# A mixture-of-experts MLP: 256-token jobs with weights stationary, changed to 128-token tiles with tokens stationary and weights streamed from a ring

**Profile.** One profiled execution on the slowest core, in us unless ns is written; L12 is line 12 of the kernel. 1 busy time (PEld: TensorE's weight loads), 2 busy tenths in 40 slices (PEclk: granted clock), 3 DMA queues, 4 the chain that ended last, 5 costly groups with the idle time before them and its releaser, 6 DMA issues.

```text
span 727.0 us, 17682 instructions
## 1 busy us (share of the span) xinstructions
PE 668.3 (92%) x4838; PEld 622.4 (86%) x4838; DVE 542.7 (75%) x1185; ACT 380.4 (52%) x1117; POOL 347.9 (48%) x374
## 2 busy tenths in 40 slices
PE   3997999999997689999998999999998999999983
PEld 2886888888886469999998999999998999999983
DVE  5554577777765836767677998899899989998971
ACT  2654878877884254322334555545454545454541
POOL 5343010100002570000044788887888888888863
PEclk9999899999999899999999999999999999999997
DMA  7448933232400111300026756655665656566512
GB/s 208 154 142 182 268 98 81 75 98 66 108 1 4 69 51 38 136 16 29 15 57 243 241 178 173 201 189 163 187 211 178 188 162 212 178 183 171 158 15 29
DMA packets 63983, 93.73 MB, mean 129 GB/s; under 512 B 6928, under 2 KB 52240, under 8 KB 63952
## 3 DMA queue, kind: packets, MB, share of 16 engines
q1 hardware_dynamic: 52336, 79.71, 34.6%
q0 software_dynamic: 8832, 12.06, 8.9%
q10 hardware_dynamic: 2784, 1.59, 0.9%
HBM read 76.30 MB, written 17.04 MB: 128 GB/s over the span
## 4 chain that ended last, share of the span: by engine, by line
PE 58%; issue 2%; DMA 1%; DVE 1%; ACT 0%; POOLq 0%; POOL 0%; SPq 0%; ACTq 0%; DVEq 0%
PE bank L993 12%; PE bank L994 12%; PE bank L995 12%; PE bank L1008 7%; PE bank L1010 6%; PE bank L1012 6%; PE bank L829 2%; PE bank L1058 1%; DMA raw_gu<-L_ffn_exp_wgu 1%; DVE wh_gu L1256 0%; POOLq L59 0%; ACT act_h L755 0%; DVE act L1418 0%; POOL out L589 0%; PE bank L958 0%
## 5 line engine op out<-in xcount | busy, mean ns | idle before, releaser
L749 ACT ACTIVATE sg<-bank 128x256 f32<-128x256 f32 x186 | 71.1, 382 | 190.1 <-PE bank L995 187.2
L993 PE MATMUL bank<-xjh,wh_gu 128*128 128x256 f32 (+1 forms) x552 | 160.5, 291 | 0.0
L994 PE MATMUL bank<-xjl,wh_gu 128*128 128x256 f32 (+1 forms) x552 | 156.3, 283 | 0.0
L995 PE MATMUL bank<-xjh,wl_gu 128*128 128x256 f32 (+1 forms) x552 | 156.2, 283 | 0.0
L527 POOL TENSOR_TENSOR wl_d<-raw_d,wh_d 128x256 fp32r<-128x256 f32 x144 | 132.7, 948 | 17.5 <-ACT wh_d L713 17.0
L1418 DVE TENSOR_TENSOR act<-sg,bank 128x256 f32<-128x256 f32 x186 | 76.7, 412 | 72.3 <-ACT act_h L755 30.2
L1008 PE MATMUL bank<-wh_d,act_h 128*128 128x256 f32 x372 | 108.8, 292 | 7.5 <-ACT act_h L755 5.0
L1261 DVE TENSOR_TENSOR wl_gu<-raw_gu,wh_gu 128x512 fp32r<-128x512 f32 x138 | 108.5, 786 | 0.0
L1010 PE MATMUL bank<-wl_d,act_h 128*128 128x256 f32 x372 | 105.2, 283 | 0.0
L1012 PE MATMUL bank<-wh_d,act_l 128*128 128x256 f32 x372 | 105.0, 282 | 0.0
L993 PEld LDWEIGHTS bank<-xjh,wh_gu 128*128 128x128 f32 (+1 forms) x552 | 101.0, 183 | 3.1
(11 more groups left out here) (168 smaller groups left out, 1314.2 us busy)
## 6 DMA issues: line engine op xcount, KB each, us to landing
raw_gu<-L_ffn_exp_wgu SPq DMA_DIRECT2D x23, 1408.0 KB, 6.9
raw_d<-L_ffn_exp_wd SPq DMA_DIRECT2D x23, 640.0 KB, 4.4
q_st<-qk_tab SPq DMA_DIRECT2D x48, 128.0 KB, 2.7
k_st<-qk_tab SPq DMA_DIRECT2D x96, 64.0 KB, 2.6
qk_tab<-qk_hl SPq DMA_DIRECT2D x8, 512.0 KB, 3.4
ctx_s<-ctx SPq DMA_DIRECT2D x8, 256.0 KB, 3.5
qk_tab<-qk_hl SPq DMA_DIRECT2D x8, 256.0 KB, 3.7
xn_tab<-xn SPq DMA_DIRECT2D x8, 256.0 KB, 2.0
```

What stands on the lines that cost most here:

```text
L993: pe.matmul(o, wh_gu[:, kd, f0:f0 + sz], high(kd), start=(kd == 0), stop=False)
L994: pe.matmul(o, wh_gu[:, kd, f0:f0 + sz], low(kd), start=False, stop=False)
L995: last = pe.matmul(o, wl_gu[:, kd, f0:f0 + sz], high(kd), start=False, stop=(kd == KD - 1))
```

**Timings so far.**

- median of 3 runs: 728.8 us (728.07 to 729.66)
- the profiled execution, its own time / its span: 728.77 / 727.0 us
- TensorE busy, matmuls: 668.3 us (92%), 4838
- VectorE, ScalarE, GpSimd busy: 542.7, 380.4, 347.9 us
- chain that ended last: TensorE 58%, of it the up products 36%, the down products 19%
- mean granted TensorE clock: 0.979 of full speed
- HBM: 76.30 MB read, 17.04 MB written

**Reference program.**

```python
def _swiglu_mlp(x, wgu, wd, inter):            # wgu 256 x 1408, wd 704 x 256
    gu = x @ wgu
    a = jax.nn.silu(gu[:, :inter]) * gu[:, inter:]
    return a @ wd
base_y = _swiglu_mlp(xt, base_wgu, base_wd, I)  # xt: layernormed tokens, 2048 x 256
probs = jax.nn.softmax((xt @ gate_w).astype(jnp.float32), axis=-1)
topw, topi = jax.lax.top_k(probs, 2)
topw = topw / jnp.sum(topw, axis=-1, keepdims=True)
cw = jnp.zeros((T, E), x.dtype).at[jnp.arange(T)[:, None], topi].add(topw)
out = base_y
for e in range(8):
    out = out + cw[:, e:e + 1] * _swiglu_mlp(xt, exp_wgu[e], exp_wd[e], I)
# x = x + out, after x = x + cross attention(layernorm(x), ctx)
```

**Modification.** Tiles of 128 tokens replace jobs of 256: 16 base tiles and 39 expert tiles (32 plus 7), each with its tokens as the stationary operand. The weights move: 384 and then 320 inner features for each up matmul, 256 columns for a down matmul. The activations come out with tokens on the partitions, so each half of a tile is turned by three TensorE transposes before its down products, and their high and low halves are made from the turned copy. All nine weight sets are split once, in 54 chunks, by ScalarE (some by VectorE) and GpSimd, spread over the front (6 chunks), attention (24), middle (6) and base (18) stages, and stored to a DRAM table. From there a set of 8448 float32 values a partition (4.3 MB) is loaded by one DMA into one of two places in SBUF, one load an expert, when the expert that used the place is done. In each expert tile TensorE loads registers that name the place and the load to wait for.

```diff
-COLS = 2 * (JOBS + 1)
+TILES = T // P
+JOBS = T * TOPK // P + E - 1
+COLS = JOBS + 1
+FA = 3 * P
+FBH = F - FA
+GU = KD * 2 * F
+DN = (FB - 1) * 2 * D + D
+SET = 2 * GU + DN
+SETS = E + 1
+NCH = 6
+CHUNK = 3 * D
+CHUNKS = SETS * NCH
...
+    split_tab = nc.dram_tensor("split_tab", (SETS, P, SET), F32, kind="Internal").ap()
...
+            def load_raw(c):
+
+                s, n = divmod(c, NCH)
+                w, d = (base_wgu, base_wd) if s == 0 else (exp_wgu[s - 1], exp_wd[s - 1])
+                dst, done = raw[c % 2], ld_raw[c % 2]
+                if n < 4:
+                    kd, half = divmod(n, 2)
+                    for p0, p1 in ((0, 64), (64, 96), (96, 128)):
+                        sp.dma_start(dst[p0:p1, 0:F], w[kd * P + p0:kd * P + p1, half * F:(half + 1) * F])\
+                            .then_inc(done, 16)
+                elif n == 4:
+                    for k in range(3):
+                        sp.dma_start(dst[:, k * D:(k + 1) * D], d[k * P:(k + 1) * P, :]).then_inc(done, 16)
+                else:
+                    sp.dma_start(dst[:, 0:2 * D].rearrange("p (k n) -> p k n", k=2),
+                                 d[3 * P:5 * P, :].rearrange("(k p) n -> p k n", p=P)).then_inc(done, 16)
+                    for p0 in (0, FSZ[-1]):
+                        sp.dma_start(dst[p0:p0 + FSZ[-1], 2 * D:3 * D], d[5 * P:F, :]).then_inc(done, 16)
+
+            def store_split(c):
+
+                s, n = divmod(c, NCH)
+                src, done = hl[c % 2][:, :, :].bitcast(F32), hl_st[c % 2]
+                cols = (F, F, F, F, CHUNK, 2 * D)[n]
+                dst = split_tab[s, :, CHUNK_AT[n]:CHUNK_AT[n] + 2 * cols].rearrange("p (t f) -> p t f", t=2)
+                sp.wait_ge(lo_rdy, c + 1)
+                for p0, p1 in ((0, P),) if n == 5 else ((0, 64), (64, 96), (96, P)):
+                    sp.dma_start(dst[p0:p1, :, :], src[p0:p1, :, 0:cols]).then_inc(done, 16)
+                if n == 5:
+                    for t in range(2):
+                        rows = slice(t * FSZ[-1], (t + 1) * FSZ[-1])
+                        sp.dma_start(split_tab[s, rows, SET - D:SET], src[rows, t, 2 * D:3 * D]).then_inc(done, 16)
+
+            def finish(c):
+
+                store_split(c)
+                if c + 2 < CHUNKS:
+                    load_raw(c + 2)
+
+            def load_set(s):
+
+                for h in range(2):
+                    sp.wait_ge(hl_st[h], at(hl_st[h], 48 * (NCH // 2) * (s + 1)))
+                if s:
+                    sp.wait_ge(ring_ld, 16 * s)
+                sp.dma_start(ring[:, s % 2, :].bitcast(F32), split_tab[s, :, :]).then_inc(ring_ld, 16)
 
             for h in range(2):
...
-                sp.dma_start(raw_d[h][:, 0:FB - 1, :],
-                             w[0:(FB - 1) * P, :].rearrange("(k p) n -> p k n", p=P)).then_inc(ld_d[h], 16)
-                sp.dma_start(raw_d[h][0:FSZ[-1], FB - 1, :], w[(FB - 1) * P:F, :]).then_inc(ld_d[h], 16)
-
-            load_gu(0, base_wgu)
-            load_d(0, base_wd)
             for h in range(2):
                 sp.wait_ge(qk_stored[h], at(qk_stored[h], 32 * (NSEG // 2)))
-            with sp.Fori(1, UNITS // 2) as i:
-                for h in range(2):
...
+            for evacuated in (q_ev, k_ev, v_ev, ge_ev):
+                sp.wait_ge(evacuated, at(evacuated, NSEG))
+            load_set(0)
+            for i in range(1, UNITS // 2):
+                for n in range(2):
+                    finish(FRONT_CHUNKS + 4 * i + n - 4)
...
+            sp.wait_ge(dn_ps, at(dn_ps, 2 * TILES))
+            load_set(2)
+            store_out(NSEG - 1, 1)
             sp.wait_ge(jobs_rdy, 1)
-            sp.wait_ge(wl_rdy, FB)
-            sp.wait_ge(wdl_rdy, FB)
-            load_gu(0, exp_wgu[expert_of(0), :, :].rearrange("u k f -> (u k) f"))
-            load_d(0, exp_wd[expert_of(0), :, :].rearrange("u k n -> (u k) n"))
-            with sp.Fori(1, NSEG // 2 - 1) as i:
-                for h in range(2):
-                    store(2 * i + h, h, i)
...
+            for e in range(2, E):
+                done = sp.value_load(donei[0:1, e - 2:e - 1], min_val=at(dn_ps, 2 * TILES),
+                                     max_val=at(dn_ps, 2 * (TILES + JOBS)))
+                sp.wait_ge(dn_ps, done)
+                load_set(e + 1)
...
+            def split_low(c, r, hi, n):
+
+                pool.wait_ge(hi, n)
+                alone(pool)
+                pool.tensor_tensor(hl[r][:, 1, :], raw[r][:, :], hl[r][:, 0, :].bitcast(F32),
+                                   ALU.subtract).then_inc(lo_rdy, 1)
...
+            def unit_chunks(i, h):
+
+                c = 4 * i + (2 * h + FRONT_CHUNKS)
+                split_low(c, 0, hi_rdy, 2 * i + (FRONT_CHUNKS + h + 1))
+                split_low(c + 1, 1, hi_odd, 2 * i + (h + 1))
...
+            def gather(t):
+
+                pool.wait_ge(tj_ps, at(tj_ps, t - 1))
+                pool.indirect_dma_start(xg[t % 2][:, :], None, xn_tab[:, :],
+                                        bass.IndirectOffsetOnAxis(toki[:, t:t + 1], 0)).then_inc(gath[t % 2], 16)
+
+            def scatter(t):
+
+                pool.wait_ge(y_rdy, at(y_rdy, TILES + t + 1))
+                if t:
+                    pool.wait_ge(scat, 16 * t)
+                pool.indirect_dma_start(out[:, :], bass.IndirectOffsetOnAxis(toki[:, t:t + 1], 0),
...
+            def split_high(c, r, uses):
+
+                sc.wait_ge(ld_raw[r], 48 * uses + 48)
+                sc.wait_ge(hl_st[r], at(hl_st[r], 48 * uses))
+                sc.activation(hl[r][:, 0, :], raw[r][:, :], ACT.Copy).then_inc(hi_rdy, 1)
...
+            def silu(m, k):
+                H = 2 * m + k
+                w = (FA, FBH)[k]
+                sc.wait_ge(g_ps, H + 1)
+                sc.wait_ge(a_rdy, at(a_rdy, H - 1))
+                sc.activation(sg[k][:, 0:w], bank[2 * k][:, 0:w], ACT.Silu).then_inc(sg_rdy, 1)
+
+            def act_high(m, k):
+
+                H = 2 * m + k
+                sc.wait_ge(aT_ps, at(aT_ps, H + 1))
+                sc.wait_ge(dn_ps, at(dn_ps, H - 1))
+                sc.activation(act_h[k][:, :], bank[5][:, 0:FA], ACT.Copy).then_inc(ah_rdy, 1)
+
+            def token_high(t, h):
+
+                sc.wait_ge(tj_ps, at(tj_ps, t + 1))
+                sc.wait_ge(u_ps, 2 * t + 2 * (TILES - 1))
+                sc.activation(xjh[h][:, :, :], view(bank[6], KD, P), ACT.Copy).then_inc(xjh_rdy, 1)
+
+            def weigh(t, h):
+
+                sc.wait_ge(dn_ps, at(dn_ps, 2 * t + 2 * (TILES + 1)))
+                if not isinstance(t, int) or t > 1:
+                    sc.wait_ge(scat, 16 * t - 16)
+                    alone(sc)
+                sc.activation(ye[h][:, :], bank[4][:, 0:D], ACT.Copy, scale=tokf[:, 1, ds(t, 1)]).then_inc(y_rdy, 1)
+
+            def mlp(m, tokens=None, weighs=None, first=False):
+
+                silu(m, 0)
+                if weighs is not None:
+                    weigh(*weighs)
+                if not first:
+                    act_high(m - 1, 1)
+                if tokens is not None:
+                    token_high(*tokens)
+                silu(m, 1)
+                act_high(m, 0)
...
-            def up(m, fb, high, low):
-
-                sz = FSZ[fb]
-                for n, (t, free, done) in enumerate(((0, sg_rdy, g_ps), (1, a_rdy, u_ps))):
-                    pe.wait_ge(free, at(free, FB * m + (fb - 1)))
+            def up(m, k, high, low, slot):
+
+                H = 2 * m + k
+                w = (FA, FBH)[k]
+                for n, (free, done) in enumerate(((sg_rdy, g_ps), (a_rdy, u_ps))):
+                    pe.wait_ge(free, at(free, H - 1))
                     alone(pe)
-                    o = bank[2 * n + fb % 2][0:sz, 0:SEG]
-                    f0 = t * F + fb * P
+                    o = bank[2 * k + n][:, 0:w]
                     for kd in range(KD):
-                        pe.matmul(o, wh_gu[:, kd, f0:f0 + sz], high(kd), start=(kd == 0), stop=False)
-                        pe.matmul(o, wh_gu[:, kd, f0:f0 + sz], low(kd), start=False, stop=False)
-                        last = pe.matmul(o, wl_gu[:, kd, f0:f0 + sz], high(kd), start=False, stop=(kd == KD - 1))
+                        f0 = CHUNK_AT[2 * kd + n] + k * FA
+                        wh, wl = (ring[:, slot, f:f + w] for f in (f0, F + f0))
+                        pe.matmul(o, high(kd), wh, start=(kd == 0), stop=False)
+                        pe.matmul(o, low(kd), wh, start=False, stop=False)
+                        last = pe.matmul(o, high(kd), wl, start=False, stop=(kd == KD - 1))
                     last.then_inc(done, 1)
 
-            def down(m, fb, h):
-                sz = FSZ[fb]
-                if fb == 0:
-                    pe.wait_ge(y_rdy, at(y_rdy, m - 1))
-                pe.wait_ge(ah_rdy, at(ah_rdy, FB * m + (fb + 1)))
-                pe.wait_ge(al_rdy, at(al_rdy, FB * m + (fb + 1)))
-                y = view(bank[4 + h], 2, D)
-                for a in range(2):
```

(212 more changed lines are left out.)

715 lines of the change are left out of this document (279 added, 436 removed).

**Outcome.** New time over old: 1.245, so slower.

The change makes the kernel slower: 908.4 us median (904.0 to 913.1) against 729.2 in the same comparison, a ratio of 1.245, 95% interval 1.236 to 1.254. The profiled execution has a span of 910.3 us.

What follows compares the result with a forecast made beforehand. The prediction took TensorE to bound both MLP stages. It summed 728.8 - 25 (experts) - 1 (base) + 13 (10 for front and attention, 3 for short experts) = 716 us, and predicted 714 us, range 682 to 750.

Steps and rivals of the forecast that it cites:

- 10 us for front and attention: Front and attention: 10 us added for some 30 MB of transfers and in-order queues that wait for chunks ahead of unit loads.
- the strongest way to the other side: Front and attention stretched 30 us by transfers and splits, register loads costing 1.2 us a tile, giving 751 us.
- The transfers' bandwidth: Attention: some 30 MB of added transfers, 190 GB/s on top of 64.
- 25 us less forecast: Expert stage: 39 tiles take 310 us, 25 less than the about 335 us of 23 jobs.
- The saving in padding: MLP stages: the gain comes from padding, as 55 tiles stand where 62 half-jobs stood.
- the 7.15 forecast: One tile on TensorE: 3.85 us of up matmuls, 2.04 of down matmuls and 1.3 of transposes make 7.15 us.
- 3 us for experts too short to cover their load: Expert stage: 3 us added for experts too short to cover a 4.3 MB load.
- loop and register loads: TensorE's queue in each expert tile: 0.8 us added, a guess between 0.3 and 1.5.
- the clock, which the prediction took as full: MLP stages: TensorE busy 39.73 of 40 us at full clock, a 256-column matmul starting every 0.12 us.
- 114 were forecast for the 16 tiles alone: Base stage: 16 base tiles take 114 us, the same as the about 115 of the eight base segments.
- the 2.8 us that I scaled: GpSimd in attention: 24 chunks at about 2.8 us each, three times 948 ns, fit, as it was busy 29 of 160 us.

**Why the prediction was wrong.**

**The outcome.** The kernel went from 729 to 908 us because SyncE's in-order queue put the storing of split weights ahead of the loads that attention needs. TensorE waited 100.6 us in attention for keys, against none before, and that stage grew from 158 to 285 us. With the loads of each unit (attention works through 12) moved ahead of the chunks of split weights (a chunk is a sixth of one weight set) in SyncE's queue, and nothing else changed, the kernel took 808 us and attention 175; with half of the chunks besides stored and loaded by one DMA instead of three, 785 us and 160.

**The step that failed: 10 us for front and attention.** The prediction let 24 chunks of splitting and some 30 MB of transfers run beside attention and added 10 us for front and attention together. It named the in-order queues, and gave 30 us as the strongest way to the other side; the growth was 127 us in attention and 21 in the front. It asked whether the work fits (GpSimd idle, bandwidth to spare) and not when each wait in the queue can end. The diff held the answer: the store of a unit's second chunk stands ahead of the unit load, it needs VectorE's split, and VectorE's split stands behind row maxima of the next unit's scores. So the load of unit n+2 could not start before unit n+1 was three quarters scored. That is a loop through four engines with about 16 us from the maxima to the first scores, of which 9.1 to 10.8 us are exposed in each of the ten units from the third on. The Trainium skill, DMA: Bandwidth & Descriptors, section Anatomy of one DMA — SWDGE (gpsimd) path, says that a semaphore wait happens on the issuing sequencer before dispatch, while the DMA engines only consume their queues. That section is written of DMAs that GpSimd issues; the trace agrees for SyncE's, with the unit's first load issued at 192.08 us, right behind the chunk's last at 191.61, while its buffer had been free since the unit that used it was scored, at 163.7 us.

**What was right about it.** The work does fit. With the order mended and the issues fewer, 24 chunks of splits and 42 MB at 263 GB/s run beside attention in 159.8 us, against 158.3 before. The transfers' bandwidth, half of the reason for the 10 us, cost nothing there that shows. That holds although the rows it was judged by, 100 to 260 us, reach 32 us into the middle stage: attention ended at 227.8 us, and moved 95 GB/s, not 64.

**The number of DMA instructions was left out.** Most took SyncE 0.4 to 1.1 us to issue, twelve for a unit and six for each of two chunks, 14 us a unit against TensorE's 13. With four fewer issues a unit, attention took 15 us less and the front 7; a part of that can be the DMA engines' own time, which fell by 6 us in attention. The Trainium skill, DMA: Bandwidth & Descriptors, section Issuing engines are not separate DMA queues, calls the time to initiate a DMA usually small relative to the DMA itself. The trace agrees for a single one (0.43 us against 2.9 us to landing for a load of keys); 24 of them a unit in one queue left SyncE no pause.

**The expert stage: 25 us less forecast, 15 us more measured (336 to 352).** The saving in padding is real: 39 tiles stand for 46 half-jobs, and a tile at full clock took 7.00 us, close to the 7.15 forecast (a sum that rounds down: 0.12 us scaled to 352 columns is 0.165 us, not 0.16, which makes 7.3). Three terms ate it. First, TensorE waited 17.1 us for gathers of the next tile's tokens, which stand behind a 4.3 MB ring load that takes 13.6 us in the same DMA engines: up to 9.6 us to land instead of 2.8. With the ring loads cut to 256 of 8448 columns, which leaves most experts without most of their weights, the stage took 331 us, 20 less, and no gather took over 3.8 us. The prediction had only 3 us for experts too short to cover their load, and no collision with the gathers. Second, loop and register loads, guessed at 0.8 us a tile with no row behind it, left TensorE idle 1.0 us a tile (39.8 us in 39 tiles), 9 us more in all; writing out the loop cut that idle to 15.9 us and the stage to 337 us. Third, the clock, which the prediction took as full: the granted clock of the stage was 0.95, against 0.99 before, and TensorE's busy time was 292.6 us, 7.5 a tile, about 20 us above 39 tiles at full clock; some 15 of them go with the clock (0.05 of 292.6). This share is read from the rows; no run tested it.

**The base stage** took 123 us, 7 more than before, where 114 were forecast for the 16 tiles alone. The router's matmuls, which the sum left out, were busy 10.9 us after and 10.3 before, so they do not explain the growth. Most of it is waits: TensorE waited 5.9 us for VectorE there, 4.3 of them for VectorE to empty the bank of the down products, and none before. Why VectorE is late is argued: the chain that ended last shows routing steps of 1.5 us on VectorE just ahead, and the change keeps the down products in one bank instead of two.

**The middle** grew by 14 us and was in no term: TensorE's waits for normalised tokens grew from 11.5 to 24.0 us, and the first store of such tokens lands after 13.8 us, behind a 4.3 MB ring load issued just ahead of it. In a run that issued that load last, and reordered the front besides, the middle gave 4 us back; the rest stays open.

**The front** grew by 21 us. TensorE's waits for the context grew from 1.4 to 15.6 us there; from the third on, each context load stands right behind a chunk's DMAs in SyncE's queue. Storing each chunk one step later cut that wait to 10.5 us, but a chunk's DMAs then stood ahead of the first unit's loads, and the stage stayed at 90 us. So the order costs time there too; how much of the 21 us an order without that fault would give back was not run.

**What to carry to other kernels.**

Before you move work to "idle" engines, follow each in-order queue through one period: for every wait that now stands ahead of an old instruction, ask when the awaited instruction can run at the earliest, counting how far ahead its own engine is pipelined. Put the loads that the next step needs ahead of background stores in the queue, and count the issues of a queue against the period as you count an engine's work. A large background load in the same DMA engines delays the small gathers behind it, so prefetch deeper than that load lasts; no run here tried that.

**What the runs showed of the hardware that I had not expected.**

A wait costs more than its length. After each of the ten waits of 9.1 to 10.8 us in attention the first block of eight value matmuls takes 3.1 to 3.6 us instead of 1.89. After the wait below, the granted clock of that stretch is 0.54, near the lower of its two levels (1.2 and 2.4 GHz); six us later it is at full. TensorE's timeline after that wait:

```profile
175.36 1.22 PE L909 MATMUL bank<-k_st,q_st 128*128 128x512 f32 x2 [9.10 <-DMA k_st<-qk_tab]
176.38 3.41 PE L929 MATMUL bank<-pT,vpad 128*128 128x256 f32 x8
...
180.42 0.70 PE L909 MATMUL bank<-k_st,q_st 128*128 128x512 f32 x2
...
180.96 1.89 PE L929 MATMUL bank<-pT,vpad 128*128 128x256 f32 x8
...
183.48 0.70 PE L909 MATMUL bank<-k_st,q_st 128*128 128x512 f32 x2
```

The windows of the same two stretches:

```profile
175.40:179.80 4.40, 4.40 (x12) 3.50 (x13) 1.29 (x2) 1.93 (x8) 0.00 (x0) 0.54 0.70 193
181.00:190.90 9.90, 9.07 (x55) 7.89 (x53) 7.62 (x14) 7.20 (x27) 3.73 (x4) 1.00 0.18 38
```

From one pair of scores to the next it is 5.06 us after the wait (175.36 to 180.42) and 3.06 us otherwise (180.42 to 183.48). Over the ten waits the first distance is 4.7 to 6.0 us, so by an estimate from these rows the restarts cost 23 us; with the 100.6 us of waiting that is nearly all of the 127 us.

GpSimd's subtraction of 128x768 values took 1.8 us, not the 2.8 us that I scaled from its 128x256 form.

A register load on TensorE's queue took 0.30 us, but from one such load to the next it was 0.7 us. A pair of tiles has five, three of them at its head.
